# AdaLN block on one core: the prologue merged with attention's constants and first weight loads, its first tokens written in place, the first projections over four PSUM banks

**Profiler page.** One profiled execution on the slowest core, in us unless ns is written; L12 is line 12 of the kernel. 1 busy time (PEld: TensorE's weight loads), 2 busy tenths in 40 slices (PEclk: granted clock), 3 DMA queues, 4 the chain that ended last, 5 costly groups with the idle time before them and its releaser, 6 DMA issues. The chain is left out here.

```text
span 3055.6 us, 47571 instructions
## 1 busy us (share of the span) xinstructions
PE 2883.6 (94%) x11826; PEld 1766.5 (58%) x11826; DVE 2644.1 (87%) x5184; ACT 2200.1 (72%) x4310; POOL 686.4 (22%) x1160
## 2 busy tenths in 40 slices
PE   4599999999999999999999999999999998499998
PEld 4356666666666666656666666666666664255554
DVE  5399999999999999999999999999999999166666
ACT  2378888888888888878888888888888887233332
POOL 0022222222222222222222222222222222133333
PEclk7799999999999999999999999999999999799999
DMA  3422222222222222222222222222222220344452
GB/s 131 110 55 54 54 54 54 55 68 54 55 54 55 54 54 55 68 56 55 54 55 54 55 54 68 54 54 54 54 54 54 49 49 8 74 105 111 106 105 61
DMA packets 183267, 193.21 MB, mean 63 GB/s; under 512 B 20696, under 2 KB 123232, under 8 KB 181984
## 3 DMA queue, kind: packets, MB, share of 16 engines
q1 hardware_dynamic: 181472, 186.12, 25.6%
q0 software_dynamic: 1536, 4.20, 0.4%
HBM read 63.89 MB, written 25.69 MB: 29 GB/s over the span
## 5 line engine op out<-in xcount | busy, mean ns | idle before, releaser
L381 PE MATMUL n_pO<-n_pr,n_va 128*65 128x512 f32 x2048 | 1053.7, 596 | 35.2 <-ACT n_oraw L474 21.5
L468 ACT ACTIVATE n_pr<-n_pT 128x512 f32<-128x512 f32 x1024 | 611.7, 597 | 155.5 <-PE n_pT L367 95.1
L483 POOL TENSOR_TENSOR n_wX<-n_T,n_C 128x184 f32<-128x184 f32 x512 | 282.1, 551 | 1740.3 <-DVE n_T L525 1337.1
L344 PE MATMUL n_pS<-n_ks,n_qs 128*128 128x512 f32 x2048 | 596.2, 413 | 19.2 <-DVE n_fmax L511 12.8
L363 PE MATMUL n_pT<-n_qs,n_ks 128*128 128x512 f32 x1024 | 514.7, 583 | 0.0
L542 DVE COPY_PREDICATED n_X<-n_T,n_X 128x720 f32<-128x720 uint8 (+2 forms) x384 | 418.3, 1089 | 18.1
L372 PEld LDWEIGHTS n_pT<-ident,n_zs 128*128 128x128 f32 x2048 | 256.4, 141 | 298.8 <-issue 277.9
L344 PEld LDWEIGHTS n_pS<-n_ks,n_qs 128*128 128x128 f32 x2048 | 364.3, 191 | 92.2 <-issue 25.4
L381 PEld LDWEIGHTS n_pO<-n_pr,n_va 128*65 128x65 f32 x2048 | 264.1, 136 | 227.5 <-issue 93.6
L542 DVE COPY_PREDICATED n_X<-n_high_bits,n_X 128x608 f32<-128x608 uint8 (+2 forms) x384 | 370.3, 964 | 7.8 <-DVE n_T L532 5.1
L459 ACT ACTIVATE n_zs<-n_zs,n_shift 128x512 f32<-128x512 f32 x512 | 353.4, 719 | 0.0
(11 more groups left out here) (138 smaller groups left out, 3878.8 us busy)
## 6 DMA issues: line engine op xcount, KB each, us to landing
n_ks<-n_hi SPq DMA_DIRECT2D x256, 128.0 KB, 2.4
n_ks<-n_lo SPq DMA_DIRECT2D x256, 128.0 KB, 2.4
n_qs<-n_hi SPq DMA_DIRECT2D x128, 128.0 KB, 2.4
n_qs<-n_lo SPq DMA_DIRECT2D x128, 128.0 KB, 2.4
attnT_scratch<-n_oraw SPq DMA_DIRECT2D x128, 128.0 KB
aT<-attnT_scratch SPq DMA_DIRECT2D x32, 512.0 KB, 4.4
rc<-recip_scratch SPq DMA_DIRECT2D x64, 256.0 KB, 8.9
n_wd<-in_L_attn_Wkv_dram SPq DMA_DIRECT2D x64, 128.0 KB, 2.4
```

Of the source, the lines that this page charges most:

```text
L344: last = pe.matmul(m.pS[(s * NB + t) % 2][:, half * 512:half * 512 + 512], m.qs[pp][h][:, part * IW + t * 128:part * IW + (t + 1) * 128], ...
L381: pe.matmul(m.pO[0:DH + 1, 0:IW], m.va[pp][:, c, h, :], m.pr[c % RING][:, 0:IW], start=(c == 0), stop=(c == CHUNKS - 1)).then_inc(pv_done, 1)
L468: act.activation(m.pr[c % RING][:, 0:IW], m.pT[c % 2][:, 0:IW], ACT.Exp).then_inc(exp_done, 1)
L483: gp.tensor_tensor(wX[:, t, 0:W], T[:, t, :], C[:, t, 0:W], ALU.subtract).then_inc(w_made, 1)
```

**Timings so far.**

| what | value |
|---|---|
| median of 3 executions | 3057.47 us (3056.57 to 3058.26) |
| the profiled execution's own time, and its span | 3057.24 us, 3055.6 us |
| mean granted TensorE clock | 0.978 of full speed |
| busy TensorE, VectorE, ScalarE, GpSimd | 94%, 87%, 72%, 22% of the span |
| TensorE busy from 0 to 21 us, 21 to 75, 75 to 87.5 | 11.19, 23.47, 0.03 us |
| VectorE busy in the same stretches | 1.98, 37.33, 3.93 us |
| TensorE, VectorE busy from 87.5 to 120 us | 21.88, 0.00 us |
| TensorE, VectorE busy from 150 to 400 us | 240.48, 240.88 us |

**Reference program.**

```python
mod = (_silu(L0_c) @ L0_wmod).reshape(L0_c.shape[0], 6, 1, -1)
sa, ca, ga, sb, cb, gb = (mod[:, i] for i in range(6))
ga = (2 * (ga >= 0) - 1) * jnp.maximum(jnp.abs(ga), 0.25)
gb = (2 * (gb >= 0) - 1) * jnp.maximum(jnp.abs(gb), 0.25)
h = _layernorm(x) * (1 + ca) + sa
# attention: q = h @ Wq, k, v = split(h @ Wkv); per head
#   sim = q k^T / 8; P = min(reversed cumsum of sigmoid(sim), 63)
#   sim += w * E[ceil P] + (1 - w) * E[floor P], with E = q @ pos_emb, w = P - floor P
#   softmax(sim) @ v, then @ Wout + b_out
x = x + ga * attention(h)
h = _layernorm(x) * (1 + cb) + sb
x = x + gb * ffn(h)        # experts weighted by thresholded softmax gates
```

**Change tried.**

`prologue` and `near_fill` become one block, which uses attention's own buffers. The constants come first on VectorE, before the condition's activation. Each sequence has a token buffer of its own, all four loads are issued at the start, and the first two slices of Wq and Wkv behind them. The modulation weights come in two loads; shift and scale of the first normalisation are computed from the first. All gates are made after the last normalisation. Sequence 0 is written straight into attention's token tile `hTb`, and the first load of tokens is gone. The first six projections go over `pM`, `pO` and the two `pT` banks in turn; the remainders of two uses are computed after both.

```diff
-def prologue(nc, x, c, wmod, hT_d, gates, consts):
+def prologue(nc, x, c, wmod, Wq, Wkv, pos_emb, hT_d, m, w, consts):
...
+        xt = [rows(m.zs[0][:, :]), rows(m.zs[1][:, :]), rows(m.zs[3][:, :]),
+              rows(w.wo[:, :, :].rearrange("p a n -> p (a n)"))]
+        xn = rows(m.zs[2][:, :])
+        hT = [[m.hTb[:, k, :] for k in range(KC)]]
...
+            load(0)
+            for i, cols in enumerate((slice(0, 2 * D), slice(2 * D, 6 * D))):
+                sp.dma_start(wm[:, :, cols], wmod.rearrange("(k p) n -> p k n", p=128)[:, :, cols]).then_inc(wm_loaded[i], 16)
+                load(1 + i)
+            load(3)
+            for half in range(2):
+                sp.dma_start(pos[half * DH:(half + 1) * DH, :], pos_emb).then_inc(pos_loaded, 16)
+            for n in range(2):
+                for which, (src, off) in enumerate(((Wq, 0), (Wkv, 0), (Wkv, H * DH))):
+                    sp.dma_start(m.wd[n][:, :, which, :], src.rearrange("(k p) n -> p k n", p=128)[:, :, n * 128 + off:n * 128 + off + 128]).then_inc(m.loaded[n], 16)
             for b in range(B):
-
                 sp.wait_ge(h_done, 4 * b + 4)
...
+                for k in range(KC):
+                    sp.dma_start(hT_d[b][:, k, :], hT[b][k]).then_inc(stored, 16)
...
+            deviation(0)
             act.wait_ge(modT_ready, 1)
             for b in range(B):
...
+                if b + 1 < B:
+                    deviation(b + 1)
...
+            pe.wait_ge(silu_done, 1)
+            pe.wait_ge(wm_loaded[0], 16)
+            modulation(pm, range(4))
+            pe.wait_ge(consts_made, 3)
+            turn(0)
+            pe.wait_ge(wm_loaded[1], 16)
+            modulation(pm_late, range(6, 10))
+            turn(1)
+            pe.wait_ge(silu_done, 2)
+            for b in range(B):
+                gate(b)
+                if b + 2 < B:
+                    turn(b + 2)
...
+            statistics(0)
+            normalise(0)
             dve.wait_ge(mod_done, 1)
...
+            for b in range(1, B):
+                statistics(b)
+                normalise(b)
...
             for b in range(B):
...
+                gates(b)
...
         for i in range(6):
-            pe_project(pe, 0, 0, i, 0, 1, 0)
-            if i in SPLITS:
-                pe_remainder(pe, 0, i)
+            pe_project(pe, 0, 0, i, 0, 1, 0, banks[i % 4], i - 3)
+            if i % 4 == 1:
+                pe_remainder(pe, 0, i - 1, banks[0])
+                pe_remainder(pe, 0, i, banks[1])
...
-        load_tokens(sp, 0)
-        load_pair(sp, 0, 0)
-        load_pair(sp, 1, 1)
         for i in SPLITS:
             place_parts(sp, 0, 0, i)
```

More of the change, by code:

```diff
@@ L41, in apart @@
     eng.sem_inc(spare)
-def prologue(nc, x, c, wmod, hT_d, gates, consts):
+def prologue(nc, x, c, wmod, Wq, Wkv, pos_emb, hT_d, m, w, consts):
     ident, modT, spare = (consts[k] for k in ("ident", "modT", "spare"))
+    W, WP = WINDOW, WINDOW + 1
     with ExitStack() as ctx:
@@ L49, in prologue @@
         sem = lambda n: ctx.enter_context(nc.semaphore(n))
[L50 to L60, removed]
@@ L61, in prologue @@
-        xn = sb("xn", [128, 8, D])
-        hT = [sb(f"hTa{i}", [128, KC, N]) for i in range(2)]
-        eps = sb("eps", [128, 1])
[L64 to L82, removed]
+        room = w.ew[:, :, :, :].rearrange("p a e n -> p (a e n)")
@@ new lines, in prologue @@
+        wm = room[:, 0:KC * 6 * D].rearrange("p (k n) -> p k n", k=KC)
+        siluB = room[:, KC * 6 * D:KC * 6 * D + KC * B * 128].rearrange("p (k b n) -> p k b n", k=KC, b=B)
+        rows = lambda t: t.rearrange("p (t d) -> p t d", d=D)
+        xt = [rows(m.zs[0][:, :]), rows(m.zs[1][:, :]), rows(m.zs[3][:, :]),
[3 more added lines that the diff above has]
+        for b in range(1, B):
+            flat = xt[b].rearrange("p t d -> p (t d)")
+            hT.append([flat[:, k * N:(k + 1) * N] for k in range(KC)])
@@ new lines, in prologue @@
+        sgn, mag = m.T[:, 0:512], m.C[:, 0:512]
+        pos, diff, steps_i = m.pr[0][:, 0:PTS], m.pr[1][:, 0:PTS], m.T3[:, 0:WP]
+        pm, pm_late, pg = m.pO, m.pM, m.pT
+        pt = [m.pS[i // 2][:, i % 2 * 512:i % 2 * 512 + 512] for i in range(4)]
+        cT, en, silu = sb("cT", [128, KC, B]), sb("en", [128, KC, B]), sb("silu", [128, KC, B])
+        st, mv = sb("st", [128, 8, 6]), [sb(f"mv{i}", [128, 8, 2]) for i in range(2)]
+        rs = [sb(f"rs{i}", [128, 8]) for i in range(2)]
+        eps = sb("eps", [128, 1])
@@ new lines, in prologue @@
+        c_loaded, pos_loaded = sem("a_c_loaded"), sem("a_pos_loaded")
+        x_loaded = [sem(f"a_x_loaded{b}") for b in range(B)]
+        wm_loaded = [sem("a_wm_first"), sem("a_wm_rest")]
+        exp_done, silu_done, eps_set = sem("a_exp"), sem("a_silu"), sem("a_eps")
+        mod_done, modT_ready = sem("a_mod"), sem("a_modT")
+        chain, filled, counted, consts_made = sem("a_chain"), sem("a_filled"), sem("a_counted"), sem("a_consts")
+        std_done, var_done, norm_done = sem("a_std"), sem("a_var"), sem("a_norm")
@@ L83, in prologue @@
+        tr_done, h_done, stored = sem("a_tr"), sem("a_h"), sem("a_stored")
+        gate_mm, gate_used = sem("a_gate_mm"), sem("a_gate_used")
         block = ctx.enter_context(nc.Block())
+        last_col = lambda t: t[:, :].rearrange("p (t w) -> p t w", w=WP)[:, :, W:WP]
         @block.sync
         def _(sp):
-            def load(b):
-                ge(sp, norm_done, b - 1)
-                sp.dma_start(xt[b % 2][:, :, :], x[b].rearrange("(t p) d -> p t d", p=128)).then_inc(x_loaded[b % 2], 16)
@@ L92, in _, with load @@
             with nc.allow_non_contiguous_dma("1024 floats of the condition, once"):
                 for k in range(KC):
-                    sp.dma_start(cT[:, k, :], c[:, k * 128:(k + 1) * 128].rearrange("b p -> p b")).then_inc(loaded, 16)
-            sp.dma_start(wm[:, :, :], wmod.rearrange("(k p) n -> p k n", p=128)).then_inc(loaded, 16)
+                    sp.dma_start(cT[:, k, :], c[:, k * 128:(k + 1) * 128].rearrange("b p -> p b")).then_inc(c_loaded, 16)
+            def load(b):
+                sp.dma_start(xt[b], x[b].rearrange("(t p) d -> p t d", p=128)).then_inc(x_loaded[b], 16)
@@ L98, in _ @@
             for b in range(B):
                 sp.wait_ge(h_done, 4 * b + 4)
[L101 to L106, removed]
+                for k in range(KC):
+                    sp.dma_start(hT_d[b][:, k, :], hT[b][k]).then_inc(stored, 16)
+            sp.wait_ge(pos_loaded, 32)
@@ L108, in _ @@
+            sp.wait_ge(stored, 16 * KC * B)
         @block.gpsimd
@@ L114, in _, with deviation @@
                              pattern=[[-1, 128]], channel_multiplier=1).then_inc(consts_made, 1)
+            gp.iota(steps_i, pattern=[[-1, WP]], base=W - 1, channel_multiplier=0).then_inc(counted, 1)
+            gp.wait_ge(counted, 1)
         @block.scalar
         def _(act):
-            act.wait_ge(loaded, 48)
+            act.wait_ge(c_loaded, 32)
             act.activation(en[:, :, :], cT[:, :, :], ACT.Exp, scale=-1.0).then_inc(exp_done, 1)
+            act.wait_ge(eps_set, 1)
+            def deviation(b):
+                act.wait_ge(var_done, b + 1)
+                act.activation(rs[b % 2][:, :], mv[b % 2][:, :, 1], ACT.Sqrt, bias=eps[:, 0:1]).then_inc(std_done, 1)
+            deviation(0)
             act.wait_ge(modT_ready, 1)
             for b in range(B):
-                act.wait_ge(var_done, b + 1)
-                act.activation(rs[:, :], mv[:, :, 1], ACT.Sqrt, bias=eps[:, 0:1]).then_inc(std_done, 1)
-                ge(act, stored[b % 2], 16 * (b // 2))
+                if b + 1 < B:
+                    deviation(b + 1)
                 for i in range(4):
@@ L134, in _, with modulation, gate @@
         def _(pe):
[L135 to L143, removed]
+            def modulation(into, chunks):
+                for ch in chunks:
+                    for k in range(KC):
+                        last = pe.matmul(into[:, ch * B:(ch + 1) * B], wm[:, k, ch * 128:(ch + 1) * 128], silu[:, k, :],
+                                         start=(k == 0), stop=(k == KC - 1))
+                last.then_inc(mod_done, 1)
+            def gate(b):
                 ge(pe, gate_used, b - 1)
@@ L150, in _, with turn @@
                 last.then_inc(gate_mm, 1)
+            def turn(b):
                 pe.wait_ge(norm_done, b + 1)
@@ L156, in _ @@
                     for t in range(4):
-                        last = pe.transpose(pt[i][:, t * 128:(t + 1) * 128],
-                                            xn[:, half * 4 + t, k * 128:(k + 1) * 128], ident[:, :])
+                        last = pe.transpose(pt[i][:, t * 128:(t + 1) * 128], xn[:, half * 4 + t, k * 128:(k + 1) * 128],
+                                            ident[:, :])
                     last.then_inc(tr_done, 1)
+            pe.wait_ge(silu_done, 1)
[11 more added lines that the diff above has]
+                    turn(b + 2)
         @block.vector
@@ L168, in link, with fill, statistics @@
```

(167 more changed lines are left out.)

3 lines of the change are left out of this document (1 added, 2 removed).

**Forecast.** The prediction took the head ahead of attention's loop, followed along VectorE, as wholly on the path: 35 us up to the first projection plus 2.5 us in the projections make 37.5 us, hence 3020 us, range 3012 to 3028.

**After the run.** Change in run time: -1.4%.

| | before | after |
|---|---|---|
| median of 4 executions each | 3057.66 us (3056.57 to 3058.26) | 3014.06 us (3013.46 to 3015.61) |
| span of the profiled execution | 3055.6 us | 3012.3 us |
| granted TensorE clock, mean | 0.978 | 0.986 |
| start of the first projection | 87.47 us | 52.53 us |
| first placed part of k | 111.29 us | 67.49 us |

The changed kernel takes 0.9857 of the time before (95% interval 0.9843 to 0.9872), 43.6 us less. At the first scores it is 43.81 us ahead (123.31 - 79.50), and at the end 43.6 us. The gain is made in the head, and the loop behind it neither adds to it nor gives it back. It has two parts: 34.94 us up to the first projection, and 8.86 us (23.82 - 14.96) from there to the first placed part of k. The placing of k, 12.0 us from there to the scores, is the same in both.

A forecast was written before the change was run, and what follows sets the result against it.

The forecast's parts named there:

- 35 us up to the first projection: Head before the first projection: it would start near 52.5 us instead of 87.47, 35 us earlier.
- 2.5 us in the projections: First projection to scores: four banks hide ScalarE's copies, k's remainder waits for both k halves; 2.5 us gained.
- First tokens at 7.5 us: Start of the merged head: first tokens come ahead of the modulation weights, at 7.5 us.
- last normalisation near 37 us: VectorE in the head: four sequences of 6.2 us each plus about 5 us of small work end near 37 us.
- gates to 51 us: VectorE behind the last normalisation: four times 3.3 us of gates, ending at about 51 us.
- projection at 52.5 us: End of the head: the first projection starts near 52.5 us, behind the gates and the block's end.
- the step from one block to the next: Between the merged head and attention: the block's end was put at about 1 us.
- the 6.2 forecast: One sequence's statistics to normalisation in the head: 9.5 us less 3.3 us of gates, so 6.2 us each.
- The 5 us added for small work: In the head: copies of the modulation, one table load on ScalarE and the position table add about 5 us.
- each engine mostly waits for another: Blocks ahead of attention's loop: engines mostly wait for each other; what the head loses, the whole time loses.
- The wait that was expected, for both k halves: In the first projections: k's remainder now waits for both k halves; counted within the 2.5 us gain.
- The rival named for a slower end: Unchanged loop runs over 1.2% slower, by lower clock or other transfer timing: about 3064 us; slower had chance 0.015.

**Why the prediction was right, and where it missed.**

The forecast was 3020 us by a sum of 35 us up to the first projection and 2.5 us in the projections; measured were 3014.06 us, by 34.94 and 8.86 us.

The main cause of the 43.6 us is the merged head: the first projection starts at 52.53 us instead of 87.47. With the merged head kept and the first projections put back on one PSUM bank, the kernel took 3022.70 us, still 35.0 us less than before (3057.73). The head was read as a sum along VectorE, and that was the right engine. When the gates were left out on VectorE, the start moved from 52.53 to 45.13 us and the kernel from 3014.06 to 3005.69 us. First tokens at 7.5 us (measured 8.27), last normalisation near 37 us (36.98), gates to 51 us (51.99), projection at 52.5 us (52.53): each of these times held within 1 us. That the last one held so closely is in part luck: the first tokens and the gates' end came up to 1 us late, and the step from one block to the next took 0.54 us instead of 1. A sequence took 6.7 us and not the 6.2 forecast, and the first 8.0: with the gates gone from between, VectorE waits about 0.4 us for ScalarE's square root, and 1.7 us in the first, with a table load. The 5 us added for small work covered it.

These 35 us are not, in the main, waits inside the prologue, in which "each engine mostly waits for another": VectorE was busy for 37.55 of the 45.59 us of its chain before. That chain, from its first statistics to its last operation ahead of the projections, shrank by only 1.87 us. The rest lay at its two ends. In front, 12.51 us (the statistics start at 8.27 us instead of 20.78): the statistics had stood in program order behind the modulation, and this behind the condition, which waited for all modulation weights, though statistics need the tokens alone. Behind, 20.56 us (21.10 before, 0.54 after): 8.9 us in which the last turns and copies were made and a store landed, 5.7 us of a block of constants, 6.4 us from the issue of a load of the stored tokens, with the weights behind it, to the first projection. Of this the load of the tokens is shown by itself: with the tokens of the first sequence loaded back at attention's start, and nothing else changed, the kernel took 3018.82 us, 4.8 more. How the other 16 us divide was read from the traces and not tried.

The step that failed is the size given to the four banks, "I expect 2.5 us from this". It named the copies hidden and a wait added, gave no working for either, and said nothing of the matmuls' own length: 3.78 us for a q half, 3.59 us for the first k half. Those are durations at half clock (1.2 GHz; the granted clock was 0.50), and that the denser order would raise the clock was left out. The granted clock from the first projection to the first placed part of k was 0.55 before and 0.89 after. Three runs settle why. With one bank put back in the changed kernel, the rest kept, the clock was at half for most of the stretch (mean 0.57) and the kernel took 3022.70 us, 8.6 more. With the four banks alone in the kernel before, after 17 us of idleness, the clock rose as it does in the changed kernel and 6.8 us were gained; so what TensorE did in the prologue is not needed for it. With one bank and TensorE's gaps filled by matmuls that nobody reads, the clock was at full from the second q half on, and the kernel took 3017.09 us. So of the 8.6 us, 5.6 are the clock (3022.70 - 3017.09) and 3.0 the rest (3017.09 - 3014.06), copies hidden less a wait added. The predicted 2.5 us was close to the second part, which a figure without working does not earn, and missed the first.

The wait that was expected, for both k halves, is there in another form. Their matmuls ran at full clock, 1.88 us each, but ScalarE copies the high part of the second k half ahead of the low part of the first, and this copy waited 1.97 us, to 66.38 us, until q's parts, in whose place it goes, had been moved away by SyncE's DMAs. The first part of k was placed at 67.49 us, right behind. So the end of the stretch is no longer TensorE's; what another order of the copies would bring was not tried.

On the clock, the Trainium skill, page "TensorE: Matmul & The Clock Gate", section "Loop structure matters more than you think", has a copy out of PSUM between groups of matmuls in its good loop, as one that does not break TensorE's warmth, with the next matmuls following immediately. Over four banks, with copies beside the matmuls, this case's trace agrees: the granted clock was 0.89. Over one bank the next matmuls can't follow immediately: each group waited 0.69 to 1.17 us for ScalarE's copy, and the first k half ran at half clock. The same page, section "A second HAM failure mode: psum-queue depth-cycling", tells of a kernel in which frequent short idling between groups made the clock swing between its two levels. The run with one bank put back shows such a swing: the clock rose for a while after 60 us and was back at half from 66 us on.

The rival named for a slower end, a loop that loses what the head gains, did not come: 43.81 us ahead at the first scores, 43.6 us at the end. Its two numbers did not fit each other: over the 2933 us behind the first scores, 1.2% is 35 us, about what the head was to bring, while the 3064 us named for it, 44 us above the forecast, would take 1.5%.

**What to carry to other kernels.**

A head that runs once is worth a timeline of its own: follow the engine that is densest, and look first at what stands in front of its first useful operation and behind its last one, since here 33 of 35 us lay there and 2 in the chain. Take matmul durations in a sparse stretch as durations of its clock, not of the instruction: here an order that removed gaps of about 1 us took two accumulated 128x512 matmuls from 3.78 us at a granted clock of 0.50 to 1.88 us at 1.00. If such gaps can't be removed, matmuls that nobody reads can fill them; here they gained 5.6 us. Then look again for what ends the stretch, since a faster engine uncovers the next wait.

**Not expected of the hardware.**

Work that nobody reads, put into the gaps of one bank, made the kernel 5.6 us faster, as told above. In the changed kernel the granted clock stood at half in the gates' last matmuls (0.50 from 44.7 to 48.6 us), at 0.91 in the 3.9 us of idleness behind them, and at half again when the projections began; with the gates left out on VectorE, the projections came 1.31 us behind the gates' matmuls and ran at full clock from the first (1.00 from 45.13 to 58.40 us). The end of one block and the start of the next took 0.54 us between VectorE's last operation and TensorE's first matmul, with the last store landed at about 44.2 us, 8 us earlier. What now bounds the head after the projections was there before, too: sixteen DMAs that place k are issued one after another, one each 0.64 us, 10.1 us from the first issue to the end of the last (67.49 to 77.57), and TensorE waits 9.2 us for the last of them.
